# When each gather of an embedding kernel may begin: a new plan of waits with a shorter lead

### Which function is being tuned?

```python
e = jnp.stack([tbl_0[ids[:, 0]], tbl_1[ids[:, 1]], ..., tbl_26[ids[:, 26]]], axis=1)   # 2048 x 27 x 128
dot = jnp.einsum('bnd,bmd->bnm', e, e)                                               # 2048 x 27 x 27
z = dot.reshape(2048, 27 * 27)[:, idx]                                               # the 351 pairs
h = jnp.concatenate([z, dense_ctx], axis=1)                                          # 2048 x 367
h = jnp.maximum(h @ W_top1 + b_top1, 0.0)                                            # 512
h = jnp.maximum(h @ W_top2 + b_top2, 0.0)                                            # 256
y = h @ W_top3                                                                       # 2048 x 1
```

### What does the change do?

Each gather, and no longer the first of every four, waits for TensorE's planned work. The lead falls from 24 steps to 5. The plan now lists chunks, groups of transposes and banks in one order, and a gather waits for the last entry that lies at least the lead ahead of the gather's own planned begin. The waits for the row buffers stay.

```diff
-FIRST_LOOKUP, FIRST_GATHER, LANDING, LEAD = 15, 9, 5, 24
+FIRST_LOOKUP, FIRST_GATHER, LANDING, LEAD, EVERY = 15, 9, 5, 5, 1
...
     for k in range(NS * ST):
-        for f in range(NC if k // ST >= NHALF else NC - 1):
-            begun.setdefault((k, f // TG), step)
-            step += GATHER_STEPS
+        tables = NC if k // ST >= NHALF else NC - 1
+        begun.update({(k, f): step + GATHER_STEPS * f for f in range(0, tables, EVERY)})
+        step += GATHER_STEPS * tables
         landed.append(step + LANDING)
-    chunks, banks = [], []
+    done = [(0, None, None)]
     step = FIRST_LOOKUP
     for n in range(NS):
         for c in range(NCH):
             step += 1 if n else FIRST_CHUNK
-            chunks.append(step)
+            done.append((step, "chunk", NCH * n + c + 1))
         for t in range(ST):
             if n < NHALF and t % 2 == 0:
                 step += HALF_STEPS
-            step = max(step, landed[ST * n + t]) + (FIRST_TILE if n == 0 and t < 2 else TILE_STEPS)
-            banks += [step - BANK_STEPS * (NB_DOT - 1 - b) for b in range(NB_DOT)]
-    return {at: [sum(done <= begin - LEAD for done in of) for of in (chunks, banks)] for at, begin in begun.items()}
+            step = max(step, landed[ST * n + t])
+            short = n == 0 and t < 2
+            done += [(step + (g + 1) * (1 if short else 2), "group", (n, t, g)) for g in range(NG if n >= NHALF else NGX)]
+            step += FIRST_TILE if short else TILE_STEPS
+            done += [(step - BANK_STEPS * (NB_DOT - 1 - b), "bank", NB_DOT * (ST * n + t) + b + 1) for b in range(NB_DOT)]
+    return {at: max(i for i in range(len(done)) if done[i][0] <= max(begin - LEAD, 0)) for at, begin in begun.items()}, done
...
-                    if f % TG == 0 and reach[k, g][0] > chunks_done:
-                        chunks_done = reach[k, g][0]
-                        pool.wait_ge(onehot_used, chunks_done)
-                    if f % TG == 0 and reach[k, g][1] > banks_done:
-                        banks_done = reach[k, g][1]
-                        pool.wait_ge(dot_done, banks_done)
+                    if f % EVERY == 0 and reach[k, f] > reached:
+                        reached = reach[k, f]
+                        step, kind, of = done[reached]
+                        if kind == "chunk":
+                            pool.wait_ge(onehot_used, of)
+                        elif kind == "bank":
+                            pool.wait_ge(dot_done, of)
+                        else:
+                            pool.wait_ge(transposed[of[1]], groups_through(of[0], of[2]))
```

More of the change, by code:

```diff
@@ L452, in _ @@
                                pattern=[[-1, P]], channel_multiplier=1).then_inc(ident_ready, 1)
-            reach = within_reach()
-            chunks_done = banks_done = 0
+            reach, done = within_reach()
+            reached = 0
             for k in range(NS * ST):
```

### What does the profiler show before the change?

How to read it: one execution, slowest core, us unless ns; L and a number is a source line. 1 busy time by engine, 2 the same in 40 slices (tenths; PEclk the granted TensorE clock), 3 DMA queues, 4 the chain that set the end, 5 groups by cost and what they waited for, 6 DMA issues and landing times.

```text
span 504.9 us, 9230 instructions
## 1 busy us (share of the span) xinstructions
PE 386.5 (77%) x3768; PEld 325.0 (64%) x3768; DVE 217.4 (43%) x462; ACT 98.1 (19%) x190; POOL 271.8 (54%) x272
## 2 busy tenths in 40 slices
PE   4989825649288998759769989797906999977996
PEld 2767624539266877658657767687805867766985
DVE  4999801311057982121117886121203988211210
ACT  2334201102011111211211111221201111212222
POOL 6887874525536775344155756635572767454200
PEclk9999965959789998888888999988966999998999
DMA  8996431523426311143143711143430652132331
GB/s 217 261 230 166 109 88 27 124 65 73 98 46 157 94 47 38 33 96 70 38 108 69 178 54 48 43 91 79 93 87 20 133 138 53 38 72 51 72 58 21
DMA packets 71138, 45.24 MB, mean 90 GB/s; under 512 B 53100, under 2 KB 59628, under 8 KB 71096
## 3 DMA queue, kind: packets, MB, share of 16 engines
q1 hardware_dynamic: 60578, 25.80, 23.5%
q0 software_dynamic: 8448, 17.32, 13.3%
q10 hardware_dynamic: 2070, 1.53, 1.2%
HBM read 38.75 MB, written 5.87 MB: 88 GB/s over the span
## 4 chain that ended last, share of the span: by engine, by line
PE 63%; issue 17%; DVE 8%; another core or an unknown queue 7%; DMA 3%; ACT 1%; ACTq 0%; SPq 0%; DVEq 0%
PE ps_hot L701 12%; PE ps_hot L703 11%; PE ps_hot L747 9%; PE ps_dot L747 7%; PE ps_h L760 7%; DVE onehot L515 6%; PE ps_tr L729 6%; PE ps_h L782 4%; PE ps_h L803 2%; DMA dots<-in_tbl 1%; PE ps_hot L718 1%; DVE table_lo L481 1%; DMA dots_scratch<-dots 1%; PE ps_hot L719 1%
## 5 line engine op out<-in xcount | busy, mean ns | idle before, releaser
L471 POOL DMA_INDIRECT rows<-in_tbl,cold_ids x264 | 270.9, 1026 | 202.4 <-issue 70.3
L515 DVE TENSOR_SCALAR onehot<-hot_ids,row_number 125x512 fp32r<-125x512 int32 x336 | 148.5, 494 | 14.8 <-PE ps_hot L703 12.5
L701 PE MATMUL ps_hot<-onehot,table_hi 125*128 125x512 f32 x336 | 136.5, 406 | 20.5 <-DVE onehot L515 12.3
L703 PE MATMUL ps_hot<-onehot,table_lo 125*128 125x512 f32 x336 | 133.1, 396 | 0.0
L701 PEld LDWEIGHTS ps_hot<-onehot,table_hi 125*128 125x128 f32 x336 | 64.3, 191 | 46.5 <-issue 28.9
L747 PE MATMUL ps_hot<-eT 128*54 128x54 f32 x1024 | 47.4, 244 | 60.3 <-issue 59.8
L747 PEld LDWEIGHTS ps_hot<-eT 128*54 128x54 f32 x1024 | 40.9, 157 | 67.4 <-issue 65.3
L703 PEld LDWEIGHTS ps_hot<-onehot,table_lo 125*128 125x128 f32 x336 | 64.4, 192 | 12.3
L531 DVE COPY eT<-ps_tr 128x512 f32<-128x512 f32 (+1 forms) x36 | 23.3, 648 | 106.2 <-PE ps_tr L729 56.8
L729 PE MATMUL ps_tr<-ident,rows 128*128 128x128 f32 x264 | 45.0, 296 | 12.7 <-issue 7.1
L760 PE MATMUL ps_h<-zT,w 128*128 128x128 f32 x360 | 52.5, 288 | 0.0
(11 more groups left out here) (39 smaller groups left out, 140.3 us busy)
## 6 DMA issues: line engine op xcount, KB each, us to landing
hot_ids<-in_hot_ids SPq DMA_DIRECT2D x40, 256.0 KB
dots_scratch<-dots SPq DMA_DIRECT2D x62, 87.8 KB
rows<-in_tbl,cold_ids POOLq DMA_INDIRECT x264
zT<-dots_scratch SPq DMA_DIRECT2D x47, 58.5 KB
w<-in_tbl SPq DMA_DIRECT2D x3, 448.0 KB
dots<-in_tbl SPq DMA_DIRECT2D x2, 560.0 KB
dots<-in_tbl SPq DMA_DIRECT2D x2, 448.0 KB
w<-in_tbl SPq DMA_DIRECT2D x1, 560.0 KB
```

The source lines that it names most:

```text
L471: pool.indirect_dma_start(out=rows[k % NR][:, f, :], out_offset=None, in_=x["cold"][f][:, :], in_offset=bass.IndirectOffsetOnAxis(ap=cold_ ...
L515: dve.tensor_scalar(onehot[:, c % NO, :], hot_ids[h % NI][0:CR, :], row, None, ALU.is_equal).then_inc(onehot_ready, 1)
L701: pe.matmul(ps_hot[h % 2][:, :], table_hi[:, c, :], onehot[:, c % NO, :], start=(c == FROM[h]), stop=False)
L703: pe.matmul(ps_hot[h % 2][:, :], table_lo[:, c, :], onehot[:, c % NO, :], start=False, stop=(c == FROM[h + 1] - 1)).then_inc(onehot_used, 1)
```

### How long did it take before?

| | before |
|---|---|
| time, median of 3 runs | 511.4 us (505.3 to 524.46) |
| the profiled execution's own time | 506.68 us |
| its span in the profile | 504.9 us |
| TensorE matmul busy | 386.5 us (77%) |
| GpSimd busy | 271.8 us (54%) |
| VectorE busy | 217.4 us (43%) |
| ScalarE busy | 98.1 us (19%) |
| GpSimd idle before gathers, until a bank of products | 53.9 + 51.2 us, 23 times |
| mean granted clock of TensorE | 0.905 |

### What did the forecast say?

The prediction took TensorE to set the end, stalled beside gathers. From 511.4 us it took 27 us of stalls and added 10 us of late rows: 494 us, between 478 and 514.

### Did it help?

Change in run time: -6.0%.

| | before | after |
|---|---|---|
| time, median of 10 runs each | 515.23 us (505.3 to 524.46) | 478.44 us (474.84 to 483.54) |
| ratio after to before | | 0.9397, 95% interval 0.933 to 0.9465 |
| span in the profile | 504.9 us | 481.2 us |
| mean granted clock of TensorE | 0.905 | 0.922 |
| waits of GpSimd, before a gather, that TensorE's work ended | 35 | 92 |

The kernel became 6.0% faster.

What follows compares the result with a forecast made beforehand.

Steps and rivals of the forecast that it cites:

- Where the time is lost: In TensorE's stretches of standing still with its operands in place; four long pieces of the chain of waits, 40.0 us.
- the four pieces: In the chain of waits before: 11.58, 6.53 and 16.32 us of no engine of the program, and 5.58 us of issue.
- The reading of the stall: At the last long piece, third tile's bank at 358.60: something engines need is fetched behind the gathers' transfers; coincidence shown, not cause.
- The longest stall should end early: At that burst of sixteen gathers: gathers let go one by one soon stop when TensorE stops; no separate size.
- its ways to the other side: Strongest: stalls stay since ten gathers can still come together, late rows added in full, about 531 us; slower by over 2%, 0.16.
- The gain of 27 us: In the four long pieces of the chain: two thirds of their 40.0 us go, 27 us.
- Late rows, 10 us: Last gathers of supertiles' fourth tiles held until the third tile's last bank: four, none, six, six; 10 us for all.
- The way to the slower side: Stalls stay and 5 + 7.5 + 7.5 us of late rows come in full: about 531 us; slower by over 2%, 0.16.

### Why was the prediction right on the time and wrong on where the gain comes from?

**The main cause.** TensorE stands still or runs slowly beside gathers that follow each other, and each gather now waits by itself for TensorE's work, so that the stream breaks off when TensorE slows. That the single waits make the gain is shown by the changed kernel with the wait taken at every fourth gather, 523.75 us (506.1 us for the kernel before, beside it), and once a tile, 597.64 us, against 478.44 us with single waits, all at the same lead. TensorE's idle time in the traces goes with it: 118.4 us before, 100.3 with single waits, 119.5 and 197.9 in the other two. With single waits and the old lead of 24 the kernel took 483.04 us. How a break helps is read from after's trace: in a short stretch TensorE's products run together again 2 us behind the last gather, in the longest stall the engines come back 4 us behind it. With the old lead the idle time without a visible cause before the products is 68.7 us, near the 73.0 of before, so for that lead this reading is not shown.

**Where the time is lost: right in part.** The prediction put it in stretches in which TensorE has its operands and does not run, and took the gathers that run beside them as the reason. The kernel before with memsets in place of its gathers took 378.78 us beside 514.5 us, so the gathers cost it some 136 us, TensorE's slower clock included. But in the longest stall TensorE did not have its operands: its products started at 382.64 behind a copy of VectorE at 382.13, which had itself stood still for 18.17 us. And in another of the four pieces, the one of 6.53 us at 307.87, TensorE was busy for 5.90 us.

**The reading of the stall: wrong.** The prediction supposed something that the engines need, fetched behind the gathers' transfers. Gathers with 5.39 MB instead of 17.32 MB left the time at 514.25 us, and plain DMAs with all the bytes and as many packets took 377.06 us. Neither bytes nor plain transfers are what is in the way. The Trainium skill (Runtime: NRT & Kernel Launch, Instruction fetch mechanics) says that an engine's instructions come in blocks of 16 KiB and that crossing into a new block is mostly hidden. The traces agree as far as they show it: 30 packets of together 0.49 MB, so 16 KB each, on the instruction queue before and after, and the same 30 in the run with plain DMAs at 377 us. From 357 to 383 us of the kernel before, around its longest stall, that queue moved no packet, so the stall did not end with such a block.

**The longest stall should end early: wrong.** It lasted 21.9 us before and 14.7 us after, 19.2 with the issue ahead of it. Twelve gathers still come together there: the third tile's last bank releases the fourth tile's last six gathers and the first four of the next tile, and the transposes, which TensorE still runs at the head of the stream, release two more. The prediction had these ten only among its ways to the other side.

**The gain of 27 us: the wrong term.** The prediction took two thirds of the four longest pieces of the chain, 40.0 us. By the two traces such long pieces gave up 8.8 us, less than the 10.2 us that late rows cost, and would have made no gain. The rest came from what the sum left out: pieces without a visible cause made up 121.2 us of the chain, most about 1 us long, and look like nothing one by one; all together they fell by 25.4 us. So it is in part luck that the time fell into the range, and it did so at its edge: 478.44 us with 478 as the lower end, a net gain of some 31 us where 17 us was forecast. The gross gain is about 41 us, an estimate: the 31 us and the 10.2 us that late rows cost.

**Late rows, 10 us: right.** TensorE waited 10.2 us for rows in after, in the fourth tiles of the first, third and fourth supertiles and not of the second, as forecast. With the lead back at 24 that wait is gone, the time without a visible cause before the products is 67.6 + 1.1 us instead of 40.6 + 2.6 us, and the total is the same within the intervals.

**The way to the slower side, 531 us if the stalls stayed and late rows came on top:** it did not come with single waits, but this is about what one wait for four gathers gave with the same lead and plan, 523.75 us. What decided the sign was the number of gathers behind one wait, and the prediction named it only in passing.

### What carries over to other kernels?

When TensorE's instructions come one by one with "issue" as the reason, look at what GpSimd does in that stretch, and sum all such pieces of the chain rather than the longest. Look at VectorE and ScalarE too: in the longest stall here TensorE waited for them. In this kernel a stream of indirect gathers is best let go one at a time by the progress of the engine that it slows; then it throttles itself, and the planned lead matters little (478.44 us with 5 steps, 483.04 with 24). The run with plain DMAs shows what is still to be had: the changed kernel is about 100 us above it, so fewer indirect DMAs may be worth more than better timed ones; no run here tried that.

### What was not expected of the hardware?

Beside indirect DMAs from GpSimd TensorE's small products ran more than ten times slower: 29 matmuls in 20 us beside 15 gathers in the run with one wait a tile, while 64 such products took 1.90 us beside four plain DMAs. VectorE and ScalarE are held as well: before, VectorE idled 89.8 us by a remote cause, and not at all so with plain DMAs or with memsets. Neither bytes (5.39 or 17.32 MB) nor full DMA engines (30% busy in the slow stretch) explain it, and the cause inside the chip is not shown by these runs.

The granted clock follows. In the run with one wait a tile it was 1.00 (2.4 GHz) in the 6 us in which TensorE ran 115 matmuls, and 0.61 on average, so at 1.2 GHz for most of the time, in the following 20 us with 29; its mean was 0.905 before, 0.922 after and 0.995 with plain DMAs. The Trainium skill (TensorE: Matmul & The Clock Gate, What's actually happening) says that the throttled clock is the default and that activity releases it, and the trace agrees. So a part of the loss is paid as slower matmuls: the same 3768 were busy for 386.5 us before, 380.9 after and 342.6 with plain DMAs.
